# Causal values between the two gate projections, and norms moved behind the slots' copy in the steps without MLP

## The chip, the cores and the metric

One of the eight cores of a Trainium2 chip runs the whole program; the others are unused. The metric is the device time of one execution in microseconds. The engines of the core run their own instruction queues in order and wait for each other on semaphores: TensorE (PE; its weight loads are shown as PEld), VectorE (DVE), ScalarE (ACT), GpSimd (POOL), and SyncE (SP), which here issues all DMAs.

## What is computed

The input is x, 8 batches of 1024 tokens of width 128, float32. Four sublayers follow, each with a residual and a LayerNorm behind it:

```python
x = layernorm(x + attn0(x))   # 16 heads of width 8, blockwise softmax
x = layernorm(x + ffn0(x))    # silu(x w1)*(x w2) -> gelu(h1) -> gelu(h2) -> w3, hidden width 512
x = layernorm(x + attn1(x))   # one causal head of width 128: softmax(x qk x^T) x ov
x = layernorm(x + ffn1(x))    # soft mixture of experts: 256 slots (16 experts x 16)

# ffn1
xn = layernorm(x) * gamma + beta
logits   = l2norm(xn) @ l2norm(mu)            # tokens x 256 slots
dispatch = softmax(logits, over the tokens)   # columns
combine  = softmax(logits, over the slots)    # rows
slot_in  = dispatch^T @ xn
h        = gelu(slot_in w1 + b1)
out      = combine @ (h w2 + b2)
```

## The kernel before

The first stage, `head_attention`, computes the first sublayer's heads for all batches and ends at about 1550 us. The change doesn't touch it. The second, `mlp_causal_experts`, holds everything else and is a software pipeline written out by hand: for every engine there is one loop `for s in range(-1, B + 2)` (to `B + 3` on DVE, POOL and SP) over steps, and in it a loop `for i in range(NT)` over eight slots of a step, and the order of the calls in these loops is the order of the engine's queue.

In step s four batches are at work: m = s + 1 (its MLP), b = s (its causal attention, one tile of 128 queries a slot), f = s - 1 (the experts' first part: tokens' norm, logits, row and column softmax) and k = s - 2 (the experts' second part: slots, expert layers, combine, output). The MLP runs in chunks of 512 tokens, c, over four slots j each, shifted by two slots (`chunk_at`); chunk 15 ends in slot 1 of step 7. In steps 7, 8 and 9 there is no MLP work besides that; step 7 has b = 7, f = 6, k = 5; step 8 has f = 7, k = 6; step 9 has k = 7. `late` in the change is true in steps 7 and 8.

Names that the prediction uses, with their lines in the kernel before:

- `gates(c, n)` (PE, matmuls on L1563) projects the chunk through w1 (bank o = 0) and w2 (bank o = 1). ACT's `gate_silu` (L1389) empties the first bank, and DVE's `gate` (L1098) the second. `Banks` gives the PSUM banks in the order of `fill_order`: banks 0 and 1 go in turn to the MLP, so gates(c+1, 1) needs the two banks of gates(c+1, 0), and `downward(c)` (L1583) the first bank of gates(c+1, 1).
- `turn_probs` (PE, L1620) turns the causal probabilities, ACT's `copy_turned` (L1424, tile pT) copies them, and `values` (PE, L1647) multiplies them with x ov, with tile ti of batch tb: the tile of the slot before. In slot 5 that is tile 4: five products, each of which shows as two matmuls. Then DVE's `residual` (L1170) takes the result. `values` fills no bank of the ring.
- `turn_x` (PE, L1598 with xu) turns the normed tokens; `row_logits` (L1662) and `col_logits` (L1669) follow; DVE's `row_max`, `col_max` take the maxima.
- `token_stats`, `norm_tokens` (DVE, tile xm, L574), then `affine` on POOL (xm, xn, sq), `guard_norms` on DVE (sumsq, L1199), `invert_norm` on POOL, `unit` on DVE (xu, L1208): the chain that ends in `turn_x`.
- `slots` (PE, L1685), `copy_slots` (DVE, slotT, L1244), `experts_in` (PE, L1692), gelu on ACT, `keep_own`, `experts_out` (L1699), `add_bias` (slot_out, L1255), `combine` (L1712).
- `add_combined` (DVE, pre_e, L1265) adds the combined output; it waits for the banks, and for both stores of the batch before, since pre_e has one buffer. `output_stats` (l_stats, L581, and l_moments), `output_rstd` on POOL, `output` (pre_e, L574: the norm), and the store of each half on SP (L998).

The calls of DVE that the change moves stand in this order before it, in a step: `output(k - 1, q)` and `norm_tokens(f, 1)` in slot 2; `copy_slots(k)`, `softmax_top(b, 3)` and `guard_norms(f, 1)` in slot 3; `finish(b, 0)`, `token_stats(b, 0)` and `residual` in slot 5; `add_combined` in slot 5 while the MLP runs, and in slot 6, each half followed by its statistics, where it doesn't.

Of the kernel before, what the change touches and what calls it, by code (L numbers as in the profile page):

```python
# [776 lines left out]
def is_batch(n):  # L777
    return 0 <= n < B


def is_chunk(c):
    return 0 <= c < 2 * B
# [97 lines left out]
def mlp_causal_experts(nc, ident, W, X, out, pairs, front, den):  # L880
# [4 lines left out]
    with ExitStack() as ctx:  # L885
# [85 lines left out]
        def group(h):  # L971
            return slice(h * QT, (h + 1) * QT)
# [118 lines left out]
        def _(dve):  # L1091
# [178 lines left out]
            def output_stats(k, q):  # L1270
                banks.wait_released(dve, ("out", k, q))
                norm_stats(dve, pre_e[:, group(q), :], l_stats[q], l_moments[q], ls[q], k)
# [8 lines left out]
            dve.wait_ge(mask_set, 1)  # L1281
            for s in range(-1, B + 3):
                m, b, f, k = s + 1, s, s - 1, s - 2
                for i in range(NT):
                    c, j = chunk_at(s, i)
                    if j == 0 and is_chunk(c - 1):
# [36 lines left out]
                    if is_batch(k - 1):  # L1323
                        for q in range(2):
                            if i == 0 and is_batch(m - 1):
                                output_stats(k - 1, q)
                            if i == 2:
                                output(k - 1, q)
                    if i == 1 and is_batch(f):
                        finish(f, 1)  # L1330
                        token_stats(f, 1)
                    if i == 2 and is_batch(f):
                        norm_tokens(f, 1)
                    if i == 3 and is_batch(f):
                        guard_norms(f, 1)
# [6 lines left out]
                    if i == 6:  # L1342
                        if is_batch(k) and not is_batch(m):
                            for q in range(2):
                                add_combined(k, q)
                                output_stats(k, q)
                        if is_batch(b):
                            norm_tokens(b, 0)
                        if is_batch(f):
                            col_max(f, 0)  # L1350
# [206 lines left out]
        def _(pe):  # L1557
# [171 lines left out]
            for s in range(-1, B + 2):  # L1729
                m, b, f, k = s + 1, s, s - 1, s - 2  # L1730
                for i in range(NT):
                    c, j = chunk_at(s, i)
                    mlp, ahead = is_chunk(c), is_chunk(c + 1)
                    if is_batch(b):
                        scores(b, i)
                    tb, ti = before(b, i)
# [31 lines left out]
                        gates(c, 3)  # L1768
                    if mlp and j in (1, 2):
                        hidden(c, 3 * j)  # L1770
                    if ahead and j == 3:
                        gates(c + 1, 1)
                    if i == 1 and is_batch(k):
# [1 line left out]
                            turn_disp(k, q)  # L1775
                    if i == 7 and is_batch(f):
                        turn_comb(f, 1)
                    if is_batch(tb):
                        values(tb, ti)
                    if is_batch(m) and i == 7:  # L1780
                        make_piece(m, 2)
# [127 lines left out]
```

## Time and profile before

| | us |
|---|---|
| median of 3 runs | 2543.13 (2541.91 to 2544.19) |
| the profiled execution | 2542.96 |
| its span | 2541.2 |
| PE busy | 2449.6 (96%) |
| DVE busy | 1761.8 (69%) |
| ACT busy | 1694.4 (67%) |
| POOL busy | 324.7 (13%) |

The span runs from the first to the last instruction that the profiler saw, and all times of rows count from its start; 1.8 us of the execution lie around it. Durations of matmuls are modelled at their end, so of two groups that follow each other the distance of their starts is what PE took for the first. An idle time in brackets stands before the instruction that it delayed, with what ended it. A group with "x8" is eight instructions in a row with the same names. The clock of a stretch is the mean of what was granted, where 1.00 is 2.4 GHz and 0.50 is 1.2 GHz, the two levels.

### The profile page before, as it was taken

How to read it: one execution, taken by the hardware profiler on the slowest of the kernel's cores; microseconds unless marked ns; L12 is line 12 of the kernel's file. 1: busy time of each engine (PE TensorE's matmuls, PEld its weight loads, DVE VectorE, ACT ScalarE, POOL GpSimd, SP SyncE). 2: the span in 40 equal slices, each digit the busy share in tenths (PEclk: the TensorE clock that was granted, in tenths of full speed). 3: DMA queues.
4: the chain of work that ended last, by engine and by line, in shares of the span. 5: the costliest groups of instructions: out<-in, count | busy, mean ns of one | idle time of the engine just before them, and what ended most of it. 6: DMA issues, size and time to landing. Idle time of an engine off the chain costs nothing. (4 is left out here: it accounts for less than half of the span.)

```text
span 2541.2 us, 43978 instructions
## 1 busy us (share of the span) xinstructions
PE 2449.6 (96%) x16846; PEld 1211.5 (48%) x16846; DVE 1761.8 (69%) x3005; ACT 1694.4 (67%) x3061; POOL 324.7 (13%) x513
## 2 busy tenths in 40 slices
PE   5999999999999999999999999999999999999986
PEld 2344344444443443443444435555656565665565
DVE  5889888888988898898899723444354544444465
ACT  1788888888888888888888844455555555555543
POOL 0100100101101101001000010111121221212121
PEclk6999999999999999999999999999999999999997
DMA  6222211301302211212110110000000000000000
GB/s 171 72 73 48 92 40 33 106 23 39 101 23 50 90 47 46 72 45 92 40 25 24 31 29 26 13 13 13 13 13 21 13 21 13 21 1 9 1 9 25
DMA packets 56976, 104.33 MB, mean 41 GB/s; under 512 B 8592, under 2 KB 33328, under 8 KB 54576
## 3 DMA queue, kind: packets, MB, share of 16 engines
q1 hardware_dynamic: 56768, 101.52, 13.9%
q8 instruction: 134, 2.20, 0.3%
q14 instruction: 74, 0.61, 0.1%
HBM read 56.90 MB, written 43.55 MB: 40 GB/s over the span
## 5 line engine op out<-in xcount | busy, mean ns | idle before, releaser
L415 ACT ACTIVATE prob<-pair 128x512 f32<-128x512 f32 x2048 | 1110.7, 595 | 254.0 <-PE pair L487 228.5
L325 DVE TENSOR_REDUCE blk_max<-pair 128x2 f32<-128x1024 f32 x512 | 626.4, 1223 | 155.9 <-PE pair L477 147.1
L500 PE MATMUL pair<-prob,v_pad 128*32 128x256 f32 x8192 | 655.0, 391 | 6.8 <-ACT prob L415 0.6
L328 DVE TENSOR_REDUCE blk_max<-pair 128x16 f32<-128x1024 f32 x512 | 621.8, 1215 | 0.0
L477 PE MATMUL pair<-k_stack,q_stack 34*128 34x512 f32 x2048 | 530.4, 463 | 23.7 <-DMA q_stack<-z_scr 12.3
L487 PE MATMUL pair<-q_stack,k_stack 34*128 34x512 f32 x2048 | 541.4, 455 | 0.3
L487 PEld LDWEIGHTS pair<-q_stack,k_stack 34*128 34x128 f32 x2048 | 251.2, 184 | 271.8 <-ACT prob L415 221.4
L477 PEld LDWEIGHTS pair<-k_stack,q_stack 34*128 34x128 f32 x2048 | 214.6, 186 | 243.2 <-issue 168.1
L500 PEld LDWEIGHTS pair<-prob,v_pad 128*32 128x32 f32 x8192 | 161.3, 108 | 309.9 <-issue 156.2
L1398 ACT ACTIVATE hid<-pair,w_g 128x512 f32<-128x512 f32 x128 | 87.3, 687 | 233.6 <-PE pair L1573 233.2
L1573 PE MATMUL pair<-hid,w_h 128*128 128x512 f32 x512 | 230.2, 593 | 0.7 <-ACT hid L1398 0.7
L1573 PE MATMUL pair<-gated,w_h 128*128 128x512 f32 x512 | 228.6, 593 | 0.0
L1573 PEld LDWEIGHTS pair<-gated,w_h 128*128 128x128 f32 x512 | 93.9, 190 | 101.4 <-issue 100.0
L1563 PE MATMUL pair<-x1T,w_w 128*128 128x512 f32 x256 | 124.1, 607 | 17.9 <-ACT silu L1389 14.5
L1573 PEld LDWEIGHTS pair<-hid,w_h 128*128 128x128 f32 x512 | 93.2, 190 | 96.2 <-issue 94.7
L1154 DVE TENSOR_TENSOR pair<-pair,mask 128x128 f32<-128x128 f32 x64 | 19.2, 300 | 170.9 <-PE pair L1611 170.8
L290 POOL TENSOR_TENSOR max_parts<-row_max,zeros 128x16 fp32r<-128x16 f32 x64 | 14.1, 221 | 962.6 <-DVE row_max L338 962.6
L1170 DVE SCALAR_TENSOR_TENSOR pre_d<-pair,row_inv,X 128x128 f32<-128x128 f32 x64 | 22.5, 351 | 129.9 <-PE pair L1647 128.7
L1098 DVE SCALAR_TENSOR_TENSOR gated<-pair,w_s,silu 128x512 f32<-128x512 f32 x64 | 47.7, 745 | 80.6 <-ACT silu L1389 61.2
L1424 ACT ACTIVATE pT<-pair 128x512 f32<-128x512 f32 (+2 forms) x96 | 43.4, 488 | 86.5 <-PE pair L1620 85.7
L1389 ACT ACTIVATE silu<-pair,w_s 128x512 f32<-128x512 f32 x64 | 44.0, 687 | 57.2 <-PE pair L1563 56.8
L1563 PEld LDWEIGHTS pair<-x1T,w_w 128*128 128x128 f32 x256 | 44.4, 191 | 67.8 <-issue 29.6
(188 smaller groups left out, 2318.4 us busy)
## 6 DMA issues: line engine op xcount, KB each, us to landing
q_stack<-q_scr SPq DMA_DIRECT2D x64, 256.0 KB
k_stack<-k_scr SPq DMA_DIRECT2D x64, 256.0 KB
q_scr<-X SPq DMA_DIRECT2D x7, 2048.0 KB, 6.9
k_scr<-X SPq DMA_DIRECT2D x14, 1024.0 KB, 10.3
X<-in_xT SPq DMA_DIRECT2D x8, 512.0 KB, 4.6
q_stack<-maxT SPq DMA_DIRECT2D x256, 4.0 KB
o_scr<-oT SPq DMA_DIRECT2D x256, 16.0 KB
inv<-r_scr SPq DMA_DIRECT2D x16, 256.0 KB, 3.3
```

The source lines that it names most:

```text
L325: dve.tensor_reduce(blk_max[:, u % 2, heads, q, 0], max_ps[half][:, :].rearrange("p (e k) -> p e k", e=2), AX_X, ALU.max).then_inc(max_tak ...
L328: dve.tensor_reduce(blk_max[:, u % 2, heads, q, 1:NBLK], max_ps[half][:, :].rearrange("p (e n k) -> p e n k", e=2, k=KBLK), AX_X, ALU.max) ...
L415: act.activation(prob[:, tile % 2, h, :], ring[bank_of(("s", tile * G + h))][:, :], ACT.Exp, scale=SCALE0).then_inc(exp_done, 1)
L477: mm = pe.matmul(max_ps[half][:, e * CH:(e + 1) * CH], q_st[g][rows, pair, q0:q0 + P], k_st[g][rows, pair, half * CH:(half + 1) * CH], sta ...
L487: pe.matmul(ring[bank_of(turn)][:, :], k_st[g][rows, h // 2, tile * P:(tile + 1) * P], q_st[g][rows, h // 2, part * CH:(part + 1) * CH], s ...
L500: mm = pe.matmul(acc[32 * h:32 * h + 32, cols], v_pad[g % 2][:, tile, h, :], prob[:, tile % 2, h, cols], start=(tile == 0 and half == 0), ...
L1098: dve.scalar_tensor_tensor(gated[:, n, :], banks.bank(name), scales["s2"][:, n:n + 1], silu[:, n % 2, :], ALU.mult, ALU.mult).then_inc(ban ...
L1389: act.activation(silu[:, n % 2, :], banks.bank(name), ACT.Silu, scale=scales["s1"][:, n:n + 1]).then_inc(banks.release(name), 1)
L1398: act.activation(dst[:, m, :], banks.bank(name), ACT.Gelu, scale=scale[:, m:m + 1]).then_inc(banks.release(name), 1)
L1424: act.activation(pT[i % 2][:, p * QT:p * QT + n, :].rearrange("p a b -> p (a b)"), banks.bank(name)[:, 0:n * P], ACT.Copy).then_inc(banks. ...
L1563: pe.matmul(banks.take(pe, name), w[:, n * P:(n + 1) * P], x1T[:, :], start=True, stop=True).then_inc(banks.full(name), 1)
L1573: mm = pe.matmul(bank, w[:, i, m * P:(m + 1) * P], src[:, i, :], start=(i == 0), stop=(i == MC - 1))
```

## The change

```diff
 # DVE
             for s in range(-1, B + 3):
                 m, b, f, k = s + 1, s, s - 1, s - 2
+                late = not is_batch(m) and is_batch(f)
...
                             if i == 0 and is_batch(m - 1):
                                 output_stats(k - 1, q)
-                            if i == 2:
+                            if i == (5 if late else 2):
                                 output(k - 1, q)
                     if i == 1 and is_batch(f):
                         finish(f, 1)
                         token_stats(f, 1)
-                    if i == 2 and is_batch(f):
+                    if i == (3 if late else 2) and is_batch(f):
                         norm_tokens(f, 1)
                     if i == 3 and is_batch(f):
                         guard_norms(f, 1)
...
                         if is_batch(k) and not is_batch(m):
                             for q in range(2):
                                 add_combined(k, q)
+                            for q in range(2):
                                 output_stats(k, q)
 # PE
                     if mlp and j in (1, 2):
                         hidden(c, 3 * j)
+                    between = ahead and i == 5 and is_batch(tb)
+                    if between:
+                        values(tb, ti)
                     if ahead and j == 3:
                         gates(c + 1, 1)
...
-                    if is_batch(tb):
+                    if is_batch(tb) and not between:
                         values(tb, ti)
```

On PE, `values` of tile 4 is issued in slot 5 between gates(c+1, 0) and gates(c+1, 1) and no longer behind them, in each of the seven steps 0 to 6 (in step 7 there is no chunk ahead). On DVE, in steps 7 and 8, the norms of both output halves of batch k - 1 go from slot 2 to slot 5, ahead of `finish` and `token_stats`; `norm_tokens(f, 1)` goes from slot 2 to slot 3, behind `copy_slots` and `softmax_top` and directly ahead of `guard_norms(f, 1)`. In steps 7, 8 and 9 both halves are added before the statistics of either. No instruction is added or taken away, and no buffer or wait is changed.

## Rows read from the trace of the kernel before

**Rows 1.** Stretches: length; busy (count) PE, PEld, DVE, ACT, POOL; clock, DMA, GB/s.
```profile
2340.00:2420.00 80.00, 78.30 (x360) 48.57 (x359) 35.50 (x136) 45.13 (x71) 13.00 (x18) 1.00 0.00 1
...
2478.00:2541.00 63.00, 42.65 (x213) 34.60 (x212) 32.48 (x129) 19.58 (x45) 11.83 (x16) 0.77 0.09 25
```

**Rows 2.** Timeline, PE, step 4, slot 5: start, duration, line, operation, count, [idle before].
```profile
2100.78 1.88 PE L1563 MATMUL pair<-x1T,w_w 128*128 128x512 f32 x4
2103.78 1.96 PE L1563 MATMUL pair<-x1T,w_w 128*128 128x512 f32 x4 [1.12 <-ACT silu L1389]
2105.58 1.05 PE L1647 MATMUL pair<-xov_first,pT 128*128 128x128 f32 x8
...
2106.69 3.74 PE L1712 MATMUL pair<-slot_out,combT 128*128 128x128 f32 x32
```

**Rows 3.** Timeline, ACT, the same slot of step 4.
```profile
2100.88 0.77 ACT L1424 ACTIVATE pT<-pair 128x512 f32<-128x512 f32 x2 [0.58 <-PE pair L1620]
...
2102.95 0.69 ACT L1389 ACTIVATE silu<-pair,w_s 128x512 f32<-128x512 f32 x1
2104.92 0.69 ACT L1389 ACTIVATE silu<-pair,w_s 128x512 f32<-128x512 f32 x1 [1.28 <-PE pair L1563]
```

**Rows 4.** Timeline, PE, slot 5 of step 0 (two rows) and step 6.
```profile
1619.02 1.95 PE L1563 MATMUL pair<-x1T,w_w 128*128 128x512 f32 x4 [1.12 <-ACT silu L1389]
...
1621.92 3.74 PE L1583 MATMUL pair<-w_w,hid 128*128 128x128 f32 x32
...
2354.95 1.96 PE L1563 MATMUL pair<-x1T,w_w 128*128 128x512 f32 x4 [1.12 <-ACT silu L1389]
```

**Rows 5.** Timeline, DVE, step 7, slots 2 to 4.
```profile
2428.22 2.38 DVE L574 TENSOR_SCALAR pre_e<-pre_e,l_moments,l_rstd 128x128 f32<-128x128 f32 x8
2430.83 1.11 DVE L574 TENSOR_SCALAR xm<-X,f_moments,f_rstd 128x128 f32<-128x128 f32 x4 [0.23 <-DVE pre_e L574]
...
2433.21 0.69 DVE L1156 TENSOR_REDUCE row_top<-pair 128x1 f32<-128x512 f32 x1
...
2435.78 0.69 DVE L1199 TENSOR_REDUCE sumsq<-sq 128x4 f32<-128x512 f32 x1 [1.69 <-POOL sq L1033]
...
2438.65 0.69 DVE L1215 TENSOR_REDUCE row_top_e<-pair 128x2 f32<-128x512 f32 x1 [1.53 <-PE pair L1662]
```

**Rows 6.** Timeline, PE, step 7: experts_in, turned tokens, column logits.
```profile
2433.03 1.97 PE L1692 MATMUL pair<-slotT,w_ew 128*128 128x64 f32 x8 [4.24 <-DVE slotT L1244]
...
2442.61 0.66 PE L1598 MATMUL pair<-ident,xu 128*128 128x128 f32 x4 [0.73 <-DVE xu L1208]
...
2461.49 3.50 PE L1669 MATMUL pair<-X,mu_unit 128*128 128x512 f32 x4 [4.46 <-DVE pre_e L1265]
```

**Rows 7.** Timeline, step 8: PE's slots, then DVE.
```profile
2481.64 3.72 PE L1685 MATMUL pair<-comb_disp,xn 128*128 128x256 f32 x16 [0.90 <-ACT comb_disp L1479]
...
2486.78 1.12 DVE L574 TENSOR_SCALAR xm<-X,f_moments,f_rstd 128x128 f32<-128x128 f32 x4 [0.23 <-DVE pre_e L574]
2488.12 0.42 DVE L1244 COPY slotT<-pair 128x256 f32<-128x256 f32 x1 [0.22 <-DVE xm L574]
...
2494.13 0.69 DVE L1215 TENSOR_REDUCE row_top_e<-pair 128x2 f32<-128x512 f32 x1 [0.70 <-PE pair L1662]
...
2502.46 0.42 DVE L1255 TENSOR_TENSOR slot_out<-pair,w_eb 128x256 f32<-128x256 f32 x1 [0.26 <-PE pair L1699]
...
2505.03 1.13 DVE L1265 SCALAR_TENSOR_TENSOR pre_e<-pair,row_inv,X 128x128 f32<-128x128 f32 x4 [2.15 <-PE pair L1712]
```

**Rows 8.** Timeline, DVE, end of step 9.
```profile
2534.66 0.87 DVE L581 BATCH_NORM_STATS2 l_stats<-pre_e 128x6 f32<-128x128 f32 x4
...
2535.86 1.09 DVE L574 TENSOR_SCALAR pre_e<-pre_e,l_moments,l_rstd 128x128 f32<-128x128 f32 x4
2537.35 1.11 DVE L574 TENSOR_SCALAR pre_e<-pre_e,l_moments,l_rstd 128x128 f32<-128x128 f32 x4 [0.41 <-POOL l_rstd L594]
```

**Rows 9.** Instructions on the tile pre_e: landing of its 16 stores.
```profile
DMA to landing us min/median/max: 2.3/2.9/5.3
```

## What the change will do to the time

> **What bounds the kernel now.** I read the page first: TensorE (PE) is busy for 96% of the span, so only what shortens PE's queue, or the chains that end PE's idle time, can pay. The table by stretches then shows two kinds of second stage. While the MLP runs PE is busy for 78.3 of 80 us at a granted clock of 1.00; in the last 63 us it is busy for 42.7 us at a mean clock of 0.77, so there the chains through VectorE (DVE), ScalarE (ACT) and GpSimd (POOL) decide [rows 1]. The change touches both: one edit works in steps 0 to 6 (MLP running), the others in steps 7, 8 and, through one reordering, 9.
>
> **Edit 1, values between the gates, steps 0 to 6.** In slot 5 PE issues gates(c+1, 0), then stands idle for 1.12 us until ACT has emptied the first bank with its silu, then issues gates(c+1, 1), the values of tile 4, and combine [rows 2]. In step 4 the ten matmuls of the values (five products of two passes) take 2106.69 - 2105.58 = 1.11 us of PE's queue [rows 2]. What they read is ready: ACT's copies of the turned probabilities end at 2101.65, ahead of the silu, whose end at 2103.64 is what gates(c+1, 1) waits for; PE has finished feeding gates(c+1, 0) at about 2102.6 (the second pair takes 2105.58 - 2103.78 = 1.80) [rows 2, 3]. So the values run from 2102.6 to 2103.7 and gates(c+1, 1) still starts at 2103.78. ACT's table load for the silu lies between, not on PE, and is why the gap is there. Nothing that gates(c+1, 1) releases becomes later, and all that stands behind the values on PE starts 1.11 us earlier. The same gap is there in all seven steps, 1.1 to 1.2 us each, the first at 1619.02 and the last at 2354.95 [rows 4].
> In steps 2 to 6 combine follows (16 products, 3.6 us) and covers the second silu: 5 x 1.11 = 5.55 us. In steps 0 and 1 there is no combine, and downward follows at once; it needs the bank that the second silu empties. That silu starts 1.14 us after gates(c+1, 1) and takes 0.69 [rows 2, 3], and PE takes 0.14 to go on, so downward can start at 1619.02 + 1.97 = 1620.99 where it stood at 1621.92 [rows 4]: 0.93 us each, 1.86 for two. Edit 1 gives 5.55 + 1.86 = 7.4 us if it is kept. For keeping it speaks that PE was busy for 98% of this part [rows 1]: the other engines wait for it, and move with it. Bounds: 0 (all given back at a later gap) and 7 x 1.12 = 7.8.
> A rule of the Trainium skill (Perfetto Trace Analysis, Matmul Optimizations) is that TensorE scales its power with its use, so that matmuls should come back to back. Here the clock is already at its full level where the seven gaps lie [rows 1], so by the rule closing them gives only the gaps, 7.4 us, and nothing on top.
>
> **Edit 2, step 7 (MLP ended, tokens of batch 6, outputs of batch 4).** DVE is the queue to read. Now it does two output norms (2.38 us), the tokens' norm (1.11), then a residual and the copy of the slots, and PE, which has emptied its queue, waits 4.24 us for that copy before experts_in [rows 5, 6]. With the output norms in slot 5 and the tokens' norm behind the copy, the copy starts 2.38 + 0.23 + 1.11 = 3.7 us earlier, and experts_in at about 2429.3. But the tokens' norm itself gains little: softmax_top of tile 3 (its maximum 0.69 us [rows 5], with mask and negation some 1.1) now stands before it, so it starts at about 2430.4 instead of 2430.83. Behind it waits the chain through POOL: the sum of squares starts 2435.78 - 2430.83 = 4.95 us after the norm's start [rows 5], so at 2435.35, and DVE stands still before it for about 3.8 us instead of 1.69, with a residual, two row maxima and the next softmax_top queued behind. After it the row maxima need not wait 1.53 us for PE as they did [rows 5], since the logits are long there. The turning of the tokens on PE, at 2442.61 now [rows 6], comes 0.43 + 1.53 + 0.1 = 2.1 us earlier.
> PE's wait has not gone, it has moved from before experts_in to before this turning, about 3.4 us long. After the old one the clock was at half level: eight small matmuls took 1.97 us [rows 6]. If the clock falls again, turning, values and logits run slow on the path and take some 1.3 us back. So 0.8 to 2.1 us are left at combine.
> In slot 5 the output norms (2.4 us) stand ahead of finish and the residual, in a stretch in which DVE then waits for PE's scores anyway; hidden. In slot 6 both combined sums now come before the statistics, so the bank that the column logits wait for is free one pair of statistics earlier, 2535.86 - 2534.66 = 1.2 us [rows 8]; it comes off their wait of 4.46 us [rows 6]. Step 7: 0.8 to 2.1 plus 1.2; I take 2.3 us gained, since the clock will probably fall. Ends: 0 (the slow stretch eats the first part and the DVE chain the second), and 2.1 + 1.2 + 1.75 = 5.0 if the shorter wait leaves the column logits, 3.50 us now at half the clock, at full clock [rows 6].
> SP's queue: the two stores of batch 4 are issued behind the norms, so some 20 us later; behind them SP has only the next stores. But add_combined of the next batch waits for both to land. They are issued at about 2451.7, land 2.9 us later in the median [rows 9], at 2454.6, and add_combined starts at about 2457: covered by 2.5 us.
>
> **Edit 2, step 8 (tokens of batch 7, outputs of batch 5).** The slots' product ends at 2481.64 + 3.72 = 2485.36, but the copy stands until 2488.12 behind the norms [rows 7]. In the new order the copy goes at 2485.45 and the tokens' norm at 2485.95, where it was at 2486.78: 0.83 earlier. The chain through POOL keeps its length, and the wait of a row maximum for PE, 0.70, goes [rows 7]. Tokens turned, logits and combine come 1.5 us earlier. Then the norms of batch 5 stand directly before add_combined of batch 6: slot_out, now at 2502.46, is ready at about 2501.4, the two norms take 2.35 us, to 2503.75, the second store lands 2.9 later, and add_combined can start at 2506.65; it stood at 2505.03 [rows 7, 9]. From there the chain is DVE's (sums, statistics, column maxima) and nothing hides it: 1.6 us lost, the 1.5 gained counted in. Ends: 1.0 with the shortest landing of 2.3, and 4.0 with the longest, 5.3 [rows 9].
> The Trainium skill (DMA: Bandwidth & Descriptors, Anatomy of one DMA) gives a fixed 2.0 us a DMA plus its bytes at 436 GB/s, for GpSimd's path: 2.6 us for 256 KB, an estimate by which the loss would be 1.3 instead of 1.6 us. These are SP's stores and the trace has their durations, so the row is used.
>
> **Step 9, the end.** Now the statistics of the first half run while PE still combines the second. In the new order they come behind the second sum, which ends just ahead of 2534.66 as before; each pair of statistics takes 1.20 us, so the last norm starts 1.2 us later than 2537.35, and the last store with it [rows 8]: 1.2 us lost, with no cover.
>
> **The sum.** -7.4 - 2.3 + 1.6 + 1.2 = -6.9 us. The profiled execution took 2542.96 us (span 2541.2), which is 0.17 below the median of 2543.13: 2536.1 for it, 2536.2 for the median.
>
> **The rivals.**
> A, the clock stays up. The waits in step 7 become shorter than the old ones (about 3.4 us where 4.24 and 4.46 stood), and the slow stretches behind them vanish: step 7 gives 5.0, step 8 costs 1.0: -7.4 - 5.0 + 1.0 + 1.2 = -10.2, 2532.9. For it: after the short waits of 0.73 us PE ran at full speed [rows 6]. Against: the mean clock of 0.77 at the end [rows 1] says that stretches with waits like these often lose it. The Trainium skill (TensorE: Matmul & The Clock Gate, Part 1) has the same two rates, half and full, for an idle and a busy array; by that rule a wait only moved is paid again, and A would fail.
> B, the late steps lose. The new wait in step 7 takes all back, and the store lands late: 0 + 4.0 + 1.2: -7.4 + 5.2 = -2.2, 2540.9; with a landing of 2.9 it is -4.6, 2538.5.
> C, the freed time comes back as a wait. Once values no longer stand behind gates(c+1, 1), PE reaches the next bank of gates or the column logits 1.1 us earlier and waits there for DVE or ACT; edit 1 gives nothing, the sum is +0.5, 2543.6. Against: combine of 3.6 us and downward of 3.6 us stand between, and no gap behind them is near.
> D, slower: the landing of the store. It stands before add_combined in steps 7 and 8. With a landing L the cost is L - 1.3 in step 8, and in step 7 L - 5.4 beyond 5.4 us. With -8.5 for the rest the change is slower from L = 7.6, and by more than 5.1 us from L = 10.2: 2548. The longest of the 16 landings was 5.3 [rows 9].
>
> **Chances.** Forecast (edit 1 kept, the late steps between -2 and +2): 0.52. A: 0.12. B: 0.17. C: 0.14. D: 0.05. About 0.2% (5.1 us) is what a measurement can tell from no change. Faster by more: forecast and A, 0.64. Within: B and C, 0.31. Slower: 0.05. The range leaves out C and D: from 2532.5 (A) to 2541.5 (B with a long landing).
>
> **What would show it.** Edit 1: in steps 0 to 6 no idle before gates(c+1, 1), ten matmuls between the two pairs, combine directly behind, the time from one step's slot 5 to the next 1.1 us shorter. Step 7: experts_in without a wait, a new one before the turned tokens, the column logits' wait near 3.3 us. Step 8: DVE idle before add_combined, ended by the store, and not by PE. Step 9: the last norm 1.2 us further behind the last sum. I am wrong if the gap stays with the values ahead of it, if a new idle of 1.1 us stands in slots 6 or 7, or if half-clock stretches in steps 7 to 9 differ by more than 3 us from now.

## The result, and the profile after

| | before | after |
|---|---|---|
| median | 2542.86 (7 runs, 2541.91 to 2544.19) | 2533.08 (7 runs, 2532.51 to 2536.10) |
| ratio of the means | | 0.9962, 95% interval 0.9952 to 0.9971 |
| span of the profiled execution | 2541.2 | 2531.1 |

The change makes the kernel 9.8 us faster (0.38%), where a gain of 6.9 us was forecast. The forecast was 2536.2, 3.1 us above, and the range from 2532.5 to 2541.5 holds the time. These are the lines of the page of the kernel after:

```profile
span 2531.1 us, 43978 instructions
...
PE 2445.7 (97%) x16846; PEld 1209.4 (48%) x16846; DVE 1759.7 (70%) x3005; ACT 1695.2 (67%) x3061; POOL 325.3 (13%) x513
```

The work is the same and the idle time is less. Where it went is read between landmarks on PE: the start of the first downward, the start of `slots` in step 7, and the end of the last output norm on DVE. The first stage, which the change doesn't touch, ended at different times in different profiled executions (the first downward stood between 1523.8 and 1534.5), so only distances are compared. The **middle** is the distance from the first downward to the slots of step 7, and the **tail** the distance from there to the last norm's end. The tail is cut at the slots of steps 8 and 9 into **step 7**, **step 8** and **step 9**. In the kernel before, these landmarks on PE are:

```profile
1524.86 3.84 PE L1583 MATMUL pair<-w_w,hid 128*128 128x128 f32 x32
...
2422.57 3.62 PE L1685 MATMUL pair<-comb_disp,xn 128*128 128x256 f32 x16
...
2518.69 3.72 PE L1685 MATMUL pair<-comb_disp,xn 128*128 128x256 f32 x16 [0.90 <-ACT comb_disp L1479]
```

With the slots of step 8 at 2481.64 [rows 7] and the end at 2538.46 (the last norm, 2537.35 + 1.11) [rows 8] the middle was 897.71, step 7 was 59.07, step 8 was 37.05, step 9 was 19.77 and the tail 115.89 us.

**Edit 1.** Timeline of the kernel after, PE (start, duration, line, operation, count, [idle before]): the first downward with slot 5 of step 0, slot 5 of steps 4 and 6, and the slots of step 7. Lines of PE and ACT stand two or three further than before.

```profile
1524.59 3.84 PE L1585 MATMUL pair<-w_w,hid 128*128 128x128 f32 x32
...
1618.74 1.95 PE L1565 MATMUL pair<-x1T,w_w 128*128 128x512 f32 x4
1620.61 3.84 PE L1585 MATMUL pair<-w_w,hid 128*128 128x128 f32 x32
...
2096.44 1.88 PE L1565 MATMUL pair<-x1T,w_w 128*128 128x512 f32 x4
2098.16 1.05 PE L1649 MATMUL pair<-xov_first,pT 128*128 128x128 f32 x8
2099.05 0.39 PE L1649 MATMUL pair<-xov_rest,pT 128*128 128x128 f32 x2
2099.44 1.96 PE L1565 MATMUL pair<-x1T,w_w 128*128 128x512 f32 x4
2101.23 3.73 PE L1714 MATMUL pair<-slot_out,combT 128*128 128x128 f32 x32
...
2347.10 1.05 PE L1649 MATMUL pair<-xov_first,pT 128*128 128x128 f32 x8
2347.99 0.39 PE L1649 MATMUL pair<-xov_rest,pT 128*128 128x128 f32 x2
2348.38 1.96 PE L1565 MATMUL pair<-x1T,w_w 128*128 128x512 f32 x4
...
2414.90 3.62 PE L1687 MATMUL pair<-comb_disp,xn 128*128 128x256 f32 x16
```

The 1.12 us before gates(c+1, 1) [rows 2, 4] are gone; the ten matmuls of the values fill them from 2098.16 to 2099.44. From gates to gates it is 3.00 us, as before (2103.78 - 2100.78), and combine follows directly. From the second gates of step 4 to those of step 6 it is 248.94 us (2348.38 - 2099.44) where it was 251.17 (2354.95 - 2103.78 [rows 2, 4]): 1.1 us less a step. The middle is 2414.90 - 1524.59 = 890.31 us; before it was 897.71. That is 7.40 us less. In ACT's rows of the same slot the second silu now follows the first by 1.96 us instead of 1.97 [rows 3], so the release of the second bank relative to the gates didn't change:

```profile
2096.53 0.77 ACT L1426 ACTIVATE pT<-pair 128x512 f32<-128x512 f32 x2 [0.57 <-PE pair L1622]
...
2098.61 0.69 ACT L1391 ACTIVATE silu<-pair,w_s 128x512 f32<-128x512 f32 x1
2100.57 0.69 ACT L1391 ACTIVATE silu<-pair,w_s 128x512 f32<-128x512 f32 x1 [1.28 <-PE pair L1565]
```

**Edit 2.** Timeline of the kernel after, DVE: steps 7, 8 and 9.

```profile
2421.01 0.41 DVE L1244 COPY slotT<-pair 128x256 f32<-128x256 f32 x1
...
2422.47 1.11 DVE L574 TENSOR_SCALAR xm<-X,f_moments,f_rstd 128x128 f32<-128x128 f32 x4
2427.43 0.69 DVE L1199 TENSOR_REDUCE sumsq<-sq 128x4 f32<-128x512 f32 x1 [3.84 <-POOL sq L1033]
...
2440.88 2.37 DVE L574 TENSOR_SCALAR pre_e<-pre_e,l_moments,l_rstd 128x128 f32<-128x128 f32 x8
...
2449.12 2.16 DVE L1265 SCALAR_TENSOR_TENSOR pre_e<-pair,row_inv,X 128x128 f32<-128x128 f32 x8
...
2489.23 0.42 DVE L1255 TENSOR_TENSOR slot_out<-pair,w_eb 128x256 f32<-128x256 f32 x1 [0.17 <-PE pair L1701]
2489.57 1.11 DVE L574 TENSOR_SCALAR pre_e<-pre_e,l_moments,l_rstd 128x128 f32<-128x128 f32 x4
2490.82 1.11 DVE L574 TENSOR_SCALAR pre_e<-pre_e,l_moments,l_rstd 128x128 f32<-128x128 f32 x4
2494.63 2.16 DVE L1265 SCALAR_TENSOR_TENSOR pre_e<-pair,row_inv,X 128x128 f32<-128x128 f32 x8 [2.69 <-DMA out<-pre_e]
...
2522.31 1.12 DVE L1265 SCALAR_TENSOR_TENSOR pre_e<-pair,row_inv,X 128x128 f32<-128x128 f32 x4 [1.42 <-PE pair L1714]
...
2526.03 2.38 DVE L574 TENSOR_SCALAR pre_e<-pre_e,l_moments,l_rstd 128x128 f32<-128x128 f32 x8 [0.23 <-POOL l_rstd L594]
```

Timeline of the kernel after, PE, from step 7 on:

```profile
2421.48 1.10 PE L1694 MATMUL pair<-slotT,w_ew 128*128 128x64 f32 x8 [0.37 <-DVE slotT L1244]
...
2432.49 1.11 PE L1600 MATMUL pair<-ident,xu 128*128 128x128 f32 x4 [3.18 <-DVE xu L1208]
...
2451.34 1.98 PE L1671 MATMUL pair<-X,mu_unit 128*128 128x512 f32 x4 [3.17 <-DVE pre_e L1265]
...
2470.12 3.72 PE L1687 MATMUL pair<-comb_disp,xn 128*128 128x256 f32 x16 [0.90 <-ACT comb_disp L1481]
...
2482.55 1.12 PE L1600 MATMUL pair<-ident,xu 128*128 128x128 f32 x4 [5.30 <-DVE xu L1208]
2484.35 3.78 PE L1664 MATMUL pair<-mu_unit,X 128*128 128x256 f32 x8 [0.69 <-ACT X L1443]
...
2507.50 3.72 PE L1687 MATMUL pair<-comb_disp,xn 128*128 128x256 f32 x16 [1.24 <-ACT comb_disp L1481]
```

In step 7 the wait of 4.24 us before experts_in [rows 6] is 0.37, and one of 3.18 us stands before the turned tokens. The column logits' wait fell from 4.46 to 3.17 us, and the logits themselves took 1.98 us where they took 3.50 [rows 6]. In step 8 add_combined waited 2.69 us for the store, 2.70 us behind the norm's end at 2491.93. In step 9 both pairs of statistics stand between the last sum and the norms. Step 7 is 2470.12 - 2414.90 = 55.22 us (3.85 less than before), step 8 is 37.38 (0.33 more), step 9, to the end at 2528.41, is 20.91 (1.14 more): a tail of 113.51, 2.4 us less. With the 7.4 of the middle that is 9.8, and the last 0.3 us of the spans' difference lies ahead of the first downward.

### The profile page after: what moved, and what is told of

Its sections match the earlier page's. It is cut to its first block and busy times, and to the rows that moved or that the text cites. A ratio compares the mean times of both kernels' runs of the same rounds, so it can differ in the third digit from the quotient of the medians.

```text
span 2531.1 us, 43978 instructions
## 1 busy us (share of the span) xinstructions
PE 2445.7 (97%) x16846; PEld 1209.4 (48%) x16846; DVE 1759.7 (70%) x3005; ACT 1695.2 (67%) x3061; POOL 325.3 (13%) x513
```

## The experiments

Each kernel is compared with runs of the kernel before on the same chip; a ratio is that of the means, with its 95% interval. The kernel before has 2542.86 us beside the change. It has 2543.93 beside the values, the late steps, the sums and the output norms alone; 2543.02 beside the tokens' norm alone, the norms in slot 3, the matmuls in steps 7 and 8 and the values in slot 1; and 2543.21 beside the change once more, the norms in slot 4 and the last two. The distances are those of the one profiled execution of each kernel.

| kernel | median, us | ratio | middle | step 7 | step 8 | step 9 | tail |
|---|---|---|---|---|---|---|---|
| before | 2542.86 | | 897.71 | 59.07 | 37.05 | 19.77 | 115.89 |
| the change | 2533.08 | 0.9962 (0.9952 to 0.9971) | 890.31 | 55.22 | 37.38 | 20.91 | 113.51 |
| the change once more | 2534.46 | 0.9965 (0.9953 to 0.9978) | 890.28 | 57.86 | 38.01 | 19.55 | 115.42 |
| values between the gates alone | 2537.12 | 0.9970 (0.9958 to 0.9981) | 890.25 | 58.98 | 37.04 | 19.77 | 115.79 |
| late steps alone | 2542.15 | 0.9993 (0.9984 to 1.0001) | 897.69 | 56.72 | 37.94 | 19.55 | 114.21 |
| sums before statistics alone | 2543.00 | 0.9995 (0.9983 to 1.0008) | 897.68 | 57.86 | 36.92 | 19.61 | 114.39 |
| output norms later alone | 2543.62 | 0.9998 (0.9985 to 1.0012) | 897.80 | 57.20 | 37.98 | 19.79 | 114.97 |
| tokens' norm later alone | 2545.64 | 1.0009 (1.0000 to 1.0018) | 897.70 | 60.91 | 37.98 | 19.79 | 118.68 |
| output norms in slot 3 | 2536.72 | 0.9975 (0.9965 to 0.9985) | 890.26 | 59.40 | 37.44 | 19.79 | 116.63 |
| output norms in slot 4 | 2530.04 | 0.9953 (0.9940 to 0.9965) | 890.28 | 55.22 | 36.25 | 18.82 | 110.29 |
| matmuls added in steps 7, 8 | 2532.12 | 0.9957 (0.9945 to 0.9970) | 890.26 | 55.50 | 36.70 | 19.61 | 111.81 |
| values earlier in slot 1 | 2534.76 | 0.9969 (0.9957 to 0.9981) | 890.23 | 57.58 | 37.86 | 19.53 | 114.97 |
| slot 4, matmuls in steps 7 to 9 | 2529.53 | 0.9940 (0.9926 to 0.9953) | 890.29 | 57.96 | 34.40 | 17.39 | 109.75 |
| the same, values earlier in slots 2 and 6 | 2526.57 | 0.9936 (0.9924 to 0.9949) | 888.61 | 56.87 | 34.02 | 17.39 | 108.28 |

### The two edits apart

The theory is that edit 1 brings all of its 7.4 us and the late steps little; the rival is that the freed time comes back as a wait, and that the late steps carry the gain. Edit 1 alone is the kernel before with

```diff
                     if mlp and j in (1, 2):
                         hidden(c, 3 * j)
+                    between = ahead and i == 5 and is_batch(tb)
+                    if between:
+                        values(tb, ti)
...
-                    if is_batch(tb):
+                    if is_batch(tb) and not between:
                         values(tb, ti)
```

> Edit 1 alone: values between the gates in steps 0 to 6, DVE's queue as before. Theory 1 (each part pays what its own gap says, and the rest of the gain comes from the late steps): five gaps of 1.11 us and two of 0.93 to 1.03 us, 7.4 to 7.6 us, so 2535.4 beside a kernel before of 2542.9, and nothing from the late steps: column logits in step 7 still 3.5 us long after a wait of 4.46. Rival (the late edits give nothing, edit 1 gives all of the 9.8 us, through something that hangs on it): 2533.

The other half alone is the kernel after without these lines.

> The three late edits alone: values where they were. Theory 1 (late steps gain 2.4 us, most of it by TensorE's clock staying up at the column logits of step 7 and the turnings of step 8): 2540.5, column logits of step 7 about 1.98 us for four matmuls. Rival as in the prediction (late edits cost 0.5 us, what came more in the changed kernel is an accident of where its stretches fall): 2543.4, column logits 3.5 us.

The middle fell by 7.46 us in the first and by 0.02 us in the second. No tail took the time back: edit 1 alone has a tail of 115.79, 0.1 below the kernel before. So rival C is out. The median of edit 1 alone lies 6.8 us below the kernel before beside it (2543.93). The late steps alone give 1.8 us by the medians, and the interval of that ratio includes no change; their one profiled tail is 1.7 us shorter. The two halves add up to 8.6 us by the medians, and the whole change measured 9.8 in one comparison and 8.8 in the other.

### The late edits one by one

Three kernels keep PE as before and take one of the three moves on DVE.

```diff
 sums before statistics alone
                         for q in range(2):
                             add_combined(k, q)
+                        for q in range(2):
                             output_stats(k, q)
 output norms later alone
-                            if i == 2:
+                            if i == (5 if late else 2):
                                 output(k - 1, q)
 tokens' norm later alone
-                    if i == 2 and is_batch(f):
+                    if i == (3 if late else 2) and is_batch(f):
                         norm_tokens(f, 1)
```

> Only the statistics behind both combined sums (steps 7, 8, 9). The wait before the column logits of step 7 becomes 4.46 - 1.2 = 3.3 us. If the shorter wait is what keeps the clock up, the logits take 1.98 instead of 3.50 us and step 7 gains 1.2 + 1.5 = 2.7, step 8 nothing, step 9 loses 1.1: 2541.3. If the clock falls all the same: gain 1.2, loss 1.1, 2542.8.

> Only the output norms go to slot 5 in steps 7 and 8; tokens' norm and statistics stay. Step 7: the tokens' norm and the slots' copy come 2.6 us earlier, the turned tokens 2.1 to 2.6. Step 8: the copy 1.2 us earlier, and add_combined waits for the store (DVE idle before it ended by the DMA), 1.1 to 1.6 us later than before with the gain counted in. No loss in step 9. Theory 1: -2.3 + 1.3 = -1.0, 2541.9. Rival (the store's wait eats more than step 7 gives): over 2543.5.

> Only the tokens' norm goes behind the slots' copy; output norms stay in slot 2, statistics as before. Theory 1 (the norm's own chain through GpSimd ends later than the copy's): step 7, copy 1.1 us earlier, tokens' norm 1.5 us later, turned tokens about as now or 1 us later; step 8, the copy 1.1 us earlier, the norm 0.4 later; no wait for a store. From the slots' product of step 7 to the last norm 115.9 us as before, +0.5 to +2; 2543 to 2545. Rival (this move carries the late gain): -1.5, 2541.5.

By their times, the first two can't be told from no change, and the third sits at the edge of slower. The profiles say what each does. With the sums first, the wait of the column logits is 3.16 us, as in the kernel after, so this move is what takes the 1.3 us off it; step 7 is 1.21 us shorter. With the output norms later alone, experts_in still waits 1.70 us (for the copy behind the tokens' norm), and the turned tokens wait 0.73 us as before; step 7 gains 1.9 us and step 8 loses 0.9. With the tokens' norm later alone, steps 7 and 8 are 1.8 and 0.9 us longer. The turned tokens hardly move (20.11 us behind the slots instead of 20.04 in step 7, 13.78 instead of 14.04 in step 8), but experts_in comes earlier, so that PE now waits 2.15 and 5.27 us before them where it waited 0.73 and 1.59, and more of the work behind runs slowly: the row logits of step 7 took 2.89 us instead of 1.99, combine of step 8 5.58 instead of 3.84.

So the tokens' norm behind the copy loses by itself. Whether it pays beside the other moves is not shown, as no kernel has the other two without it. Timeline of the kernel with the output norms later alone, PE, step 7:

```profile
2432.34 3.62 PE L1686 MATMUL pair<-comb_disp,xn 128*128 128x256 f32 x16
...
2450.35 0.66 PE L1599 MATMUL pair<-ident,xu 128*128 128x128 f32 x4 [0.73 <-DVE xu L1208]
...
2458.87 3.74 PE L1713 MATMUL pair<-slot_out,combT 128*128 128x128 f32 x32
```

Here the turned tokens stand 18.01 us behind the slots and combine 26.53. With all of the moves it is 17.59 and 27.37 (27.21 in the change once more): the tokens are 0.4 us earlier, but behind a wait of 3.18 us PE runs slower, and combine is 0.7 to 0.8 us later. In step 8 add_combined stands 24.26 us behind the slots here, and 24.51 and 24.36 in the change. By the medians the three moves apart come to +1.4 us (-0.9, -0.3 and +2.6) and together to -1.8, but each of these comes with an interval of 4 to 7 us. The kernel to try is the change without this move.

### The output norms elsewhere

In the kernel after, DVE stands idle for 3.84 us behind the tokens' norm, in step 7 and in step 8, while POOL works. This kernel puts the two output norms there, so that the store of step 8 lands long before it is needed, and leaves step 9 in its old order.

```diff
-                            if i == (5 if late else 2):
+                            if i == 2 and not late:
                                 output(k - 1, q)
...
                         norm_tokens(f, 1)
+                    if i == 3 and late and is_batch(k - 1):
+                        for q in range(2):
+                            output(k - 1, q)
```

> The changed kernel with the output norms of steps 7 and 8 in slot 3, behind the tokens' norm and ahead of guard_norms, and with each half's statistics behind its sum again in step 9. Theory 1 (the store's wait in step 8 and the order of the statistics in step 9 are what the late edits give back): the two norms (2.36 us) lie in VectorE's wait of 3.84 us for GpSimd, the store lands long before add_combined, which then waits for TensorE: 1.1 to 2.6 us less in step 8, and 1.1 less in step 9, 2.2 to 3.7 less than the changed kernel, about 2530. Rival (the clock takes it back, or the DVE chain in step 8 is as long without the store): within 0.5 us of the changed kernel, 2533.

It was slower than the change: a tail of 116.63, and a median 3.6 us above 2533.08 and 2.3 above 2534.46, each from another comparison. Timeline of this kernel, DVE, step 7:

```profile
2423.25 1.12 DVE L574 TENSOR_SCALAR xm<-X,f_moments,f_rstd 128x128 f32<-128x128 f32 x4
2424.52 3.99 DVE L574 TENSOR_SCALAR pre_e<-pre_e,l_moments,l_rstd 128x128 f32<-128x128 f32 x4
2428.66 1.11 DVE L574 TENSOR_SCALAR pre_e<-pre_e,l_moments,l_rstd 128x128 f32<-128x128 f32 x4 [0.15 <-DVE pre_e L574]
2429.92 0.69 DVE L1199 TENSOR_REDUCE sumsq<-sq 128x4 f32<-128x512 f32 x1
```

And POOL, the same stretch:

```profile
2424.45 1.26 POOL L1026 TENSOR_TENSOR xm<-xm,w_gamma 128x512 f32<-128x512 f32 x1 [4.42 <-DVE xm L574]
2425.79 1.26 POOL L1029 TENSOR_TENSOR xn<-xm,w_beta 128x512 f32<-128x512 f32 x1
2427.13 1.04 POOL L1033 TENSOR_TENSOR sq<-xn 128x512 f32<-128x512 f32 x1
```

The same four norms took 3.99 us beside POOL's three operations and 1.11 us when POOL was done; in step 8 it was 3.99 and 1.12 again. Taken alone, the first of the four took 1.27 us, until 2425.79, where POOL's first operation ended at 2425.71; the second took 1.42 us, until 2427.14, where POOL's second ended at 2427.05. So DVE did not share the time, it stood until POOL's operation was over, and the sum of squares came 1.7 us later than it did in the kernel after (2429.92 - 2423.25 = 6.67 from the tokens' norm instead of 4.96). The first aim was met: add_combined in step 8 waited for PE (2.15 us) and not for the store. It didn't pay for the chain. The Trainium skill (SBUF — State Buffer, Who interferes with whom) has this rule: VectorE in a mode that uses both ports and GpSimd lock a shared pair of ports for a whole instruction, and the other one blocks. The rows don't show the mode, but the durations agree.

The next kernel puts them in slot 4, behind `keep_own`, where POOL is idle and DVE waits for PE's row logits.

```diff
+                    if i == 4 and late and is_batch(k - 1):
+                        for q in range(2):
+                            output(k - 1, q)
```

> The changed kernel with the output norms of steps 7 and 8 in slot 4, behind keep_own, where VectorE waits 2.6 and 3.6 us for TensorE and GpSimd is idle, and with each half's statistics behind its sum again in step 9. Theory 1 (the placing of the last kernel but one failed because VectorE's norms ran beside GpSimd's long operations, 3.99 instead of 1.11 us for four): the norms take 2.4 us here, the store is down before add_combined, which waits for TensorE: 1.3 to 2.7 us less in step 8, 1.1 in step 9; the tail 110 to 111.5, about 2530.5. Rival (norms in that place are as slow, or the chain to slot_out gets longer by them): 2533 or more.

Timeline of this kernel, DVE, step 8:

```profile
2482.96 1.11 DVE L574 TENSOR_SCALAR pre_e<-pre_e,l_moments,l_rstd 128x128 f32<-128x128 f32 x4
2484.22 1.11 DVE L574 TENSOR_SCALAR pre_e<-pre_e,l_moments,l_rstd 128x128 f32<-128x128 f32 x4
2486.68 0.69 DVE L1215 TENSOR_REDUCE row_top_e<-pair 128x2 f32<-128x512 f32 x1 [1.34 <-PE pair L1669]
...
2491.85 1.13 DVE L1265 SCALAR_TENSOR_TENSOR pre_e<-pair,row_inv,X 128x128 f32<-128x128 f32 x4 [2.15 <-PE pair L1719]
2493.64 1.12 DVE L1265 SCALAR_TENSOR_TENSOR pre_e<-pair,row_inv,X 128x128 f32<-128x128 f32 x4 [0.66 <-PE pair L1719]
```

The norms take 1.11 us each, the store is covered, and step 8 is 36.25 us, 1.8 us shorter than in the second execution of the change and 1.1 shorter than in the first. The median is 4.4 us below that of the change in the same comparison (2534.46). Step 9 has the old order here (4.94 us from the last sum to the end instead of 6.10), so 1.2 of the 4.4 us are from there. The size of the rest is uncertain: of its five runs three took 2529.87 to 2530.04 us, and two 2533.47 and 2533.82.

### The clock

The first trace of the kernel after had its column logits at full clock (1.98 us), and the forecast had expected half. Is it the shorter wait that keeps the clock up? The unchanged kernel after was run again.

> The changed kernel itself, once more, beside the three below. Theory 1: from the slots' product of step 7 to the last norm 113 to 114.5 us, as in the first trace (113.5) and in the late edits alone (114.2), the difference being how long the half clock lasts at the column logits of step 7; from the first downward to that product 890.3 us as in every kernel with edit 1. Rival: the first trace was an outlier, and the tail is 115.9 as before.

Timeline of that second execution, PE, step 7:

```profile
2451.99 3.78 PE L1671 MATMUL pair<-X,mu_unit 128*128 128x512 f32 x4 [3.17 <-DVE pre_e L1265]
```

The wait is the same 3.17 us, and the logits took 3.78 us instead of 1.98. In the other kernels with a wait of 3.16 or 3.17 us these four matmuls took anything from 1.98 to 3.78 us (2.55, 2.90 and 3.49 among them); after a wait of 4.46 or 4.47 us they took 3.02, 3.48, 3.50 and 3.78. So the wait's length alone doesn't decide it here. Step 7 took 57.86 us in the one and 55.22 in the other, with the same instructions; step 9, where the last combine took 5.41 us instead of 6.33, was 1.36 us shorter. The medians (9.8 and 8.8 us below the kernel before beside them) say the same: the middle is worth 7.4 in both, and the rest of the gain moves by about a microsecond from one comparison to the other. The Trainium skill (TensorE: Matmul & The Clock Gate, Part 1) says that the chip's look at the array's activity runs freely and doesn't start anew with the kernel, so that the number of slow matmuls at a kernel's start differs from run to run. The rows agree with such a scatter, here in a kernel's last steps; they don't show its cause.

The clock of the tail as a whole did change with the late moves. Stretches from the slots of step 7 to the end, in the order of [rows 1], of the kernel before and of the kernel after:

```profile
2422.57:2538.46 115.89, 85.87 (x453) 67.60 (x451) 70.15 (x265) 44.15 (x102) 27.00 (x34) 0.84 0.05 16
2414.90:2528.41 113.51, 82.19 (x453) 64.94 (x451) 69.24 (x265) 43.87 (x102) 26.93 (x34) 0.88 0.05 15
```

The mean granted clock is 0.84 before, and 0.84 with the values between the gates alone. With all of the late moves it is 0.88, and in three more executions (the change once more, late steps alone, values earlier in slot 1) 0.89, 0.90 and 0.89. Of the moves alone the sums before the statistics have 0.89, the output norms 0.86 and the tokens' norm 0.85, one trace each. With two levels, 1.00 and 0.50, this is an estimate of 37 us at half clock before and 23 to 27 us with the late moves.

What the clock costs in the late steps was then asked directly. This kernel adds matmuls whose result nobody reads on PE before the turned tokens of steps 7 and 8, where it waits.

```diff
+                    if i == 4 and s in (7, 8):
+                        pe.wait_ge(pre_done, 59 if s == 7 else 64)
+                        for _ in range(4 if s == 7 else 7):
+                            pe.matmul(outp[:, D:CH], w1[:, 0:P], w2[:, 0:CH - D], start=True, stop=True)
                     if i in (1, 4) and is_batch(f):
                         turn_x(f, i // 4)
```

> The changed kernel with extra matmuls on TensorE, whose result nobody reads, in its waits before the turned tokens: four products of 128x128 by 384 columns in step 7 (2.6 us at full clock, its wait is 3.2) and seven in step 8 (4.6 us, its wait is 5.3). Nothing else changes. Theory 1 (the half clock after these waits is on the path): step 8, row logits 1.9 instead of 3.78 us, combine 3.7 instead of 5.82, some 2.5 us less at add_combined; step 7, 1.0 to 1.5 less at combine: 3 to 4 us less than the changed kernel, 2529.5. Rival (behind the waits DVE, ACT and the store set the pace, the clock does not matter): same as the changed kernel.

Timeline of this kernel, PE, step 8:

```profile
2478.28 4.68 PE L1760 MATMUL pair<-w_w 128*128 128x384 f32 x14
2483.75 0.66 PE L1600 MATMUL pair<-ident,xu 128*128 128x128 f32 x4 [0.79 <-DVE xu L1208]
2485.11 1.99 PE L1664 MATMUL pair<-mu_unit,X 128*128 128x256 f32 x8 [0.70 <-ACT X L1443]
...
2488.56 3.84 PE L1714 MATMUL pair<-slot_out,combT 128*128 128x128 f32 x32 [0.87 <-DVE slot_out L1255]
```

The row logits took 1.99 us and not 3.78, and combine started 17.2 us behind the slots (2488.56 - 2471.32), where it was 19.6 in the kernel after (2489.71 - 2470.12). But DVE then waited 3.45 us for the store, which landed later behind its norms than in the kernel after (2.69), and add_combined was 1.6 us earlier instead of 2.35. Step 8 as a whole is 0.7 to 1.3 us shorter. The medians give 1.0 us against 2533.08 and 2.3 against 2534.46, from other comparisons. The five runs of this kernel lie within 0.8 us (2531.89 to 2532.71), those of the change within 3.6 and 3.3 us.

### Other slots, and the best kernel

The same gap stands, smaller, in front of other pairs of gates (0.78 us in slot 1 of steps 0 and 1). This kernel puts values ahead there as well.

```diff
-                    between = ahead and i == 5 and is_batch(tb)
+                    between = is_batch(tb) and (ahead and i == 5 or not is_batch(k) and (
+                        ahead and i == 1 or mlp and (i == 2 or i == 6 and not is_batch(f))))
```

> The changed kernel with values between the gates also in slots 1 and 2 of steps 0 and 1 and in slot 6 of step 0, where PE waits 0.34 to 1.12 us for the silu and has nothing else to put there. Theory 1 (edit 1 pays min(gap, values) at every such gap): 0.2 + 0.4 + 1.1 in step 0, 0.2 + 0.4 in step 1, 2.3 us less than the changed kernel. Rival (with values gone from behind the gates, hidden waits for the last gate of DVE): under 1 us.

It brought nothing: the middle is 890.23. In slots 2 and 6 the new lines stood behind gates(c, 3) and so moved nothing, and in slot 1 the gap before the gates shrank to 0.56 us and downward then waited for the second silu. That run tells only of slot 1: the gain that was expected in slots 2 and 6 wasn't tried by it. The last kernels bring that, and more matmuls in step 9.

```diff
 in both: the norms in slot 4 and the matmuls in steps 7 and 8 as above, and in step 9
+            def busy(n, cols=CH - D): ...
                         if i == 2:
+                            if s == 9: busy(1)
                             slots(k)
                         if i == 3:
+                            if s == 9: busy(1, 2 * D)
                             experts_in(k)
                         if i == 4:
+                            if s == 9: busy(2)
                             experts_out(k)
                         if i == 5:
+                            if s == 9: busy(1, 2 * D)
                             combine(k)
 in the last one alone
+                    early = is_batch(tb) and mlp and not is_batch(k) and (i == 2 or i == 6 and not is_batch(f))
+                    if early:
+                        values(tb, ti)
                     if mlp and j == 0:
                         gates(c, 3)
```

> The last one with extra matmuls that nobody reads in TensorE's waits: before the turned tokens of steps 7 and 8, and before slots, experts_in, experts_out and combine of step 9. Theory 1 (clock and store wait are separate costs, and with the store's wait gone the clock saves its full 2.5 us in step 8, and 2.5 at the last combine): 3 to 5 us less than the kernel above, about 2526.5; combine of step 9 3.8 us instead of 6.3. Rival (behind the waits others set the pace): within 1 us of it.

> The last one with values ahead of gates(c, 3) also in slot 2 of steps 0 and 1 and slot 6 of step 0, this time really ahead of it. Theory 1 (each gap pays min(gap, values), less what the second silu keeps): 0.4 + 0.9 in step 0, 0.4 in step 1, 1.7 us less from the first downward to the slots' product of step 7, 888.6. Rival (hidden waits for the last gate of VectorE instead): 890.3.

In the first of the two, with the store covered by the norms in slot 4, the added matmuls now pay: step 8 is 34.40 us instead of 36.25, and step 9, with its combine in 3.84 us instead of 5.47, is 17.39 instead of 18.82. That is 3.3 us, and yet the medians differ by 0.5 only: this execution's step 7 was 57.96 us where that of the kernel compared was 55.22, with its column logits at 3.78 instead of 1.98. Its five runs spread likewise: three from 2529.53 to 2530.51, two at 2525.90 and 2526.27. Of the last kernel four runs lie within 0.7 us of each other (2525.95 to 2526.62) and one at 2530.65. Its middle is 888.61, 1.7 us less, from values ahead of gates(c, 3). It is the fastest: 2526.57 us, 16.6 below the kernel before and 7.9 below the change in the same comparison.

## Why the prediction was right, and where it was off

**Edit 1** was forecast at 7.4 us and measured 7.40, 7.46 alone, and between 7.4 and 7.5 in every kernel that has it unchanged. The path of the argument holds: the values fit between the gates, gates to gates stays 3.00 us, combine and downward follow directly, and no later gap opens (C is out). In step 0 downward stands 1.87 us behind gates(c+1, 1), where the forecast had 1.97. [Rows 1] show the clock at the gap of step 6 only; from 1550 to 2430 us as a whole it was granted at 1.00 in the kernel before, so the gain is that of the gaps, as forecast.

**Step 7** was forecast at 2.3 us and gained 3.85 in the first trace. Up to the column logits it went as argued: the turned tokens stand 17.59 us behind the slots instead of 20.04 [rows 6], 2.45 earlier (forecast 2.1), behind a wait of 3.18 us (forecast 3.4), combine 1.2 earlier (forecast 0.8 to 2.1), and 1.3 us were taken off the column logits' wait (forecast 1.2). The term that was wrong is the last: the forecast kept the logits' slow time of 3.50 us, since "the clock will probably fall", and this execution had 1.98. Four executions with the same step 7 (the change twice, late steps alone, values earlier in slot 1) took 55.22, 57.86, 56.72 and 57.58 us. Their gains of 3.85, 1.21, 2.35 and 1.49 us have a mean of 2.2: the forecast's size is that of the mean, and its term for the clock no single value.

**Step 8** was forecast at a loss of 1.6 us. It lost 0.33, and in the other three executions 0.96, 0.89 and 0.81. The mechanism held: add_combined waited for the store (2.69 us) and not for PE. Two terms of it were too large. slot_out was to be about 1.1 us earlier than before, although the same paragraph has the tokens and combine 1.5 us earlier, and was 1.7 (19.11 us behind the slots instead of 20.82 [rows 7]), since the turned tokens came 1.6 us earlier and slot_out with them; the store landed after 2.70 us instead of 2.9. So add_combined stood 1.1 us later and not 1.6 (24.51 behind the slots, before 23.39 [rows 7]). Behind it the column maxima stood 0.9 us later, and in the first trace the turning of comb_disp ran at full clock (1.06 us twice), which gave half of that back; in the second it took 3.42 us in one piece.

**Step 9** was forecast at a loss of 1.2 us, and from the last sum's start to the end it is 6.10 us (2528.41 - 2522.31), before 4.96 (2538.46 - 2533.50): 1.14. This part is the same in every kernel with the new order. The way to the last sum was held for fixed, and isn't: 14.81 us behind the slots in the kernel before and in the first trace of the change, 13.43 to 13.45 in the other three executions, where the last combine took 5.4 us instead of 6.3. There step 9 loses nothing as a whole (19.55 against 19.77).

**The sum.** The late steps were forecast at +0.5 us. By the four executions they come to -2.4, -0.5, -1.7 and -0.9, a mean of -1.4, each against the one traced tail of the kernel before (edit 1 alone repeats that tail to 0.1 us); the medians give -1.8 for them alone, with an interval from -4.1 to +0.3. So the traces have a gain where a loss was forecast, and the excess of 9.8 over 6.9 us stands there. By the means of the four, step 7 gained 2.2 us (forecast 2.3), step 8 lost 0.7 (forecast 1.6) and step 9 lost 0.1 (forecast 1.2). The mis-sized terms are slot_out and the landing in step 8 (0.5 us together) and, through the clock, what follows add_combined there and the last combine in step 9; in the first trace it was the column logits of step 7 in place of the last combine. The prediction named as a sign of being wrong that the half-clock stretches of steps 7 to 9 differ by more than 3 us from before. That sign came: the estimate is 10 to 14 us less. That the clock stays as it was in these steps is the premise that failed, and that the time fell into the range does not bear it out. Rival A (-10.2, 2532.9) comes nearest to the first trace in its total. It said that shorter waits keep the clock up. Less of the late steps ran at half clock indeed, but not all: behind the moved wait of 3.18 us in step 7 the turned tokens took 1.11 us instead of 0.66 and the row logits 2.27 instead of 1.99. And the equal waits of 3.17 us before logits of 1.98 and of 3.78 us speak against the length of the wait as the reason. Rival B took step 7 as 0, and no kernel with all of the late moves showed that. D didn't come about: the store that counted landed in 2.7 us.

What stays open is why the clock falls in one execution and not in the other at the same place, and whether the tokens' norm behind the copy pays beside the others. That matmuls added in PE's waits take 3.3 us off steps 8 and 9 is shown in two traces against one; nothing was tried before the column logits of step 7, where executions of one kernel still differ by up to 2.6 us.

## What to carry to other kernels

Where the engine that bounds a stretch waits a microsecond for another one to empty a bank, look in its own queue for a small piece of work whose inputs are ready and put it in: if what it stands ahead of was waiting anyway and no gap follows, the gain can be read to 0.1 us from the profile before. In a stretch in which many engines wait, run the change without each of its moves as well as each move alone: the tokens' norm alone lost 2.8 us in the tail, and nothing shows that it wins beside the others, since the kernel without it is missing. Here the chain that this move started earlier only moved PE's wait, and what ran slowly behind it took more than was gained. And before filling an engine's idle time look at who works beside it. Where half-clock stretches lie on the path, one profiled execution is not enough to size a term of one or two microseconds.

## What was not expected of the hardware

- VectorE's norms of fp32 in SBUF, four of 128x128, take 1.11 us alone and 3.99 us beside three operations of GpSimd (1.26, 1.26 and 1.04 us): idle time of VectorE while GpSimd works isn't free for them.
- After the same wait of 3.17 us, in two executions of the same kernel, four matmuls of 128x512 took 1.98 us and 3.78 us.
- The first downward, ahead of which no edit moves anything, stood up to 10.8 us apart between profiled executions (1523.8 to 1534.5), while the middle repeated to 0.1 us. The clock goes with it: from 1440 to 1530 us it was granted at 0.83, 0.89 and 0.91 in the three executions with the first downward at 1529.6 or later, and at 0.98 in the other eleven, all at 1525.8 or earlier. Totals of two profiles hide what distances between landmarks show.
